# Attention by heads instead of by batch groups

### What does this kernel compute?

```python
kv = einsum('bhil,bhjl->bijhl', k_, v_)            # k = v = ctx, so kv is symmetric in i and j
y = irfft(rfft(kv, 512) * rfft(ssm_kernel, 512))[..., :L]
out = y + kv * D[None, None, None, :, None]
out = einsum('bijhl,bhil->bjhl', out, q_)          # q = layernorm(x)
x = x + out
xf = layernorm(x).reshape(-1, 256)
combine = two best of softmax(xf @ w_gate), their weights through softmax again
x = x + sum_e combine[:, e] * (gelu(xf @ W1[e] + b1[e]) @ W2[e] + b2[e])
```

### What was edited?

The work on attention goes by heads. A head's 16 batches x 8 dimensions lie on the 128 partitions, and a group of four heads (all batches) feeds the experts. The products of dimensions are now the stationary operand of the convolution, and the Toeplitz matrix moves. The sum over i of Y_ij q_i is written as q_j times the sum of Y_ij over i, plus the sum of Y_ij (q_i - q_j). The first part is the slot d = 0, convolved from k_j times the total over the dimensions. In the second part the product for the pair j, j + d serves row j with a plus sign and row j + d with a minus sign; constant matrices of +1 and -1 (`gather`) do this on TensorE for d = 1 to 3. For d = 4 every pair stands twice already, and a plain sum does. The shifted q come from a round trip through memory: q is stored twice in a row and read back shifted. The loops are unrolled. The logits have rows on the output's partitions.

```diff
-            def convolve(g, s, first=False):
...
-                    nc.tensor.matmul(yp[:, 0:2 * n], toep[:, h, 0:P], k, start=True, stop=False)
-                    nc.tensor.matmul(yp[:, n:2 * n], toep[:, h, P:2 * P], k[:, 0:n],
-                                     start=False, stop=True).then_inc(y_ok, 1)
+            def convolve(h, first=0, last=ND):
+                for d in range(first, last):
+                    n = ND * h + d
+                    u = n // 2
+                    if n % 2 == 0:
+                        after(pe, z_ok, u - 1)
...
+                    o = y_ps[u % 2][:, (n % 2) * L:(n % 2 + 1) * L]
+                    k = kv[:, h % KVR, d].rearrange("p c i -> p (c i)")
+                    nc.tensor.matmul(o, k[:, 0:P], toep[:, h, :], start=True, stop=False)
+                    m = nc.tensor.matmul(o[:, P:L], k[:, P:2 * P], toep[:, h, 0:P], start=False, stop=True)
...
+            def fold(h):
...
+                pe.wait_ge(z_ok, units_after(h, 3))
+                after(pe, x2_ok, h)
+                o = f_ps[:, (h % 2) * L:(h % 2 + 1) * L]
+                for d in range(1, ND - 1):
+                    m = nc.tensor.matmul(o, gather[:, d - 1, :], z[:, h % ZR, d, :], start=d == 1, stop=d == ND - 2)
+                m.then_inc(fold_ps, 1)
...
+            def spread_q(h):
+                sp.wait_ge(xn_ok, h + 1)
+                for r in range(2):
+                    sp.dma_start(scratch[h, :, r * DH:(r + 1) * DH, :], qx[:, h % QR, 0, :]).then_inc(spilled, 16)
+                sp.wait_ge(spilled, 32 * (h + 1))
+                src = bass.AP(tensor=scratch.tensor, offset=scratch[h, 0, 1, 0].offset,
+                              ap=[[2 * DH * L, B], [L, DH], [1, (ND - 1) * L]])
+                sp.dma_start(qx[:, h % QR, 1:ND, :].rearrange("p d l -> p (d l)"), src).then_inc(far_in[h % QR], 16)
...
+            def times_q(u):
...
+                dve.wait_ge(y_ok, u + 1)
+                zo = 2 * u % (ND * ZR) * L
+                qo = 2 * u % (ND * QR) * L
+                nc.vector.tensor_tensor(z_flat[:, zo:zo + 2 * L], y_ps[u % 2][:], qx_flat[:, qo:qo + 2 * L],
+                                        ALU.mult).then_inc(z_ok, 1)
...
+            def residual(h):
+                dve.wait_ge(fold_ps, h + 1)
+                dve.wait_ge(sum_ok, h + 1)
+                nc.vector.tensor_tensor(x_sb[:, h, :], x_sb[:, h, :], f_ps[:, (h % 2) * L:(h % 2 + 1) * L],
+                                        ALU.add).then_inc(x2_ok, 1)
+                stats_2(h)
...
+            def difference(h):
+                pool.wait_ge(far_in[h % QR], 16 * (h // QR + 1))
+                q = qx[:, h % QR, 1:ND, :]
+                near = bass.AP(tensor=q.tensor, offset=qx[:, h % QR, 0, :].offset, ap=[q.ap[0], [0, ND - 1], [1, L]])
+                nc.gpsimd.tensor_tensor(q, q, near, ALU.subtract).then_inc(qd_ok, 1)
+            def plain(h):
+                xs = x_sb[:, h, :]
+                pool.wait_ge(z_ok, units_after(h, 0))
+                nc.gpsimd.tensor_tensor(xs, xs, z[:, h % ZR, 0, :], ALU.add).then_inc(near_ok, 1)
+                pool.wait_ge(near_ok, h + 1)
+                pool.wait_ge(z_ok, units_after(h, ND - 1))
+                nc.gpsimd.tensor_tensor(xs, xs, z[:, h % ZR, ND - 1, :], ALU.add).then_inc(sum_ok, 1)
...
             def logits(g):
...
+                    for c in range(NC):
+                        nc.tensor.matmul(o, xh[:, c, tok], wgr[:, c].rearrange("p r e -> p (r e)"),
+                                         start=c == 0, stop=False)
+                    for c in range(NC):
+                        m = nc.tensor.matmul(o[:, 0:E], xl[:, c, tok], wgr[:, c, 0, :],
+                                             start=False, stop=c == NC - 1)
```

More of the change, by code:

```diff
@@ L38, with chunk_of, units_after @@
 EULER = 2.718281828459045
+HG = 4
+NG = H // HG
+TOK = HG * P
+RING = 4
+KSLOTS = 8
+KVR = 3
+QR = 4
+ZR = 2
+LOW_POOL = 4
+QD_DVE = 2
+CHUNKS = ((0, 1), (1, 2), (2, 4), (4, 8), (8, 12), (12, 16))
+def chunk_of(h):
+    return next(i for i, (a, b) in enumerate(CHUNKS) if a <= h < b)
+def units_after(h, d):
+    return (ND * h + d) // 2 + 1
 def block_kernel(nc, x, k_src, toep_src, d_src, wgate, w1, b1t, w2, b2, out):
@@ new lines, in block_kernel @@
+        lexp = sb("lexp", [P, HG, E])
+        lsum = sb("lsum", [P, HG])
+        lrec = sb("lrec", [P, HG])
+        rest = sb("rest", [P, HG, E])
+        second = sb("second", [P, HG])
+        exp2 = sb("exp2", [P, HG])
+        raw2 = sb("raw2", [P, HG])
+        eq = sb("eq", [P, HG, E])
+        eqr = sb("eqr", [P, HG, E])
+        first = sb("first", [P, HG])
+        tdif = sb("tdif", [P, HG])
+        texp = sb("texp", [P, HG])
+        tden = sb("tden", [P, HG])
+        tw = sb("tw", [P, HG, 2])
@@ L164, in block_kernel @@
         xn_ok = sem("xn_ok")
-        xnT_ps = sem("xnT_ps")
-        qx_ok = [sem(f"qx_ok{i}") for i in range(2)]
+        qd_ok = sem("qd_ok")
+        qd_dve = sem("qd_dve")
+        ksum_ok = sem("ksum_ok")
         kv_ok = sem("kv_ok")
@@ L222, in _ @@
         def _(sp):
[L223 to L240, removed]
@@ L251, in _, with store @@
+            def store(h):
+                sp.wait_ge(out_ok, h + 1)
+                sp.dma_start(rows_x(out, h), x_sb[:, h, :]).then_inc(stored, 16)
+            load_k(0)
+            load_toep(0)
+            load_k(1)
+            load_toep(1)
+            load_x(2)
+            load_k(2)
+            load_toep(2)
+            spread_q(0)
+            spread_q(1)
+            load_x(3)
+            load_k(3)
+            spread_q(2)
+            spread_q(3)
+            load_toep(3)
             for c in range(NC):
@@ L257, in _ @@
             sp.dma_start(b2_sb[:], b2).then_inc(w_in, 16)
[L258 to L266, removed]
+            for h in range(HG, HG + QR):
+                spread_q(h)
+                if h == HG:
+                    load_x(4)
+                if h == HG + 1:
+                    load_toep(4)
+            load_k(4)
+            load_x(5)
+            load_toep(5)
+            for t in range(NG):
+                for h in range(HG * t + 2 * HG, min(HG * t + 3 * HG, H)):
+                    spread_q(h)
+                    if h == 2 * HG:
+                        load_k(5)
+                for h in range(HG * t, HG * (t + 1)):
+                    store(h)
+            sp.wait_ge(stored, 16 * H)
         @block.tensor
@@ new lines, in combine_T, with spread @@
+            def combine_T(g):
+                pe.wait_ge(route, (g + 1) * ROUTE)
+                for t in range(HG):
+                    m = nc.tensor.transpose(sp_ps[:, t * P:(t + 1) * P],
+                                            comb2[:, t].rearrange("p a r -> p (a r)"), ident[:])
+                m.then_inc(cT_ps, 1)
+            def spread(g, e, banks=1):
+                if g == 0 and e == 0:
+                    pe.wait_ge(pickr_ok, 1)
+                pe.wait_ge(cT_ok, g + 1)
+                if e >= banks:
+                    pe.wait_ge(hw_ok, g * E + e - banks + 1)
+                nc.tensor.matmul(last_sp[e % banks][:], pickr[:, e, :], cT[:], start=True, stop=True).then_inc(cb_ok, 1)
@@ L480, in _ @@
-            with nc.tensor.Fori(1, G - 1) as t:
-                iteration(t, True, True, True)
-            iteration(G - 1, True, True, False)
-            last_group(G - 1)
+            pe.wait_ge(ident_ok, 1)
+            convolve(0)
+            convolve(1)
+            fold(0)
+            convolve(2)
+            fold(1)
+            convolve(3)
+            fold(2)
+            fold(3)
+            convolve(4)
+            normed_T(0)
+            for t in range(NG - 1):
+                h = HG * t + HG
+                logits(t)
+                convolve(h + 1)
+                fold(h)
+                up(t, 0)
+                up(t, 1)
+                convolve(h + 2)
+                combine_T(t)
+                up(t, 2)
+                fold(h + 1)
+                spread(t, 0)
+                up(t, 3)
+                spread(t, 1)
+                convolve(h + 3)
+                spread(t, 2)
+                up(t, 4)
+                spread(t, 3)
+                up(t, 5)
+                fold(h + 2)
+                spread(t, 4)
+                up(t, 6)
+                spread(t, 5)
+                up(t, 7)
+                fold(h + 3)
+                spread(t, 6)
+                if h + 4 < H:
+                    convolve(h + 4, 0, 2)
+                spread(t, 7)
+                if h + 4 < H:
+                    convolve(h + 4, 2)
+                down(t, 0, range(E))
+                normed_T(t + 1)
+                for tile in range(1, HG):
+                    down(t, tile, range(E))
@@ new lines, in _ @@
+            t = NG - 1
+            logits(t)
+            for e in range(6):
+                up(t, e)
+            combine_T(t)
+            spread(t, 0, 2)
+            spread(t, 1, 2)
+            for e in range(2, E):
```

(195 more changed lines are left out.)

914 lines of the change are left out of this document (307 added, 607 removed).

### What does the profiler show before the change?

The page is one execution under the profiler, slowest core; times in us unless marked ns, Lnnn a source line. Parts: engine busy times, 40 slices in busy tenths (PEclk is TensorE's granted clock), DMA queues, the critical chain, the costliest instruction groups (busy, mean ns, idle before and its releaser), DMA issues.

```text
span 237.1 us, 3509 instructions
## 1 busy us (share of the span) xinstructions
PE 204.3 (86%) x1048; PEld 154.6 (65%) x1048; DVE 187.9 (79%) x466; ACT 87.1 (37%) x160; POOL 129.5 (55%) x153
## 2 busy tenths in 40 slices
PE   0197666494989999989999999899999999999995
PEld 0074445262856568959766679688776797866784
DVE  5889998999888998998949989998479873723711
ACT  2270603130244374622243574141444363355500
POOL 6884887697545787625435994546345620307000
PEclk9999999959799999999999999999999999999999
DMA  6999120020002000000140000001000000100011
GB/s 226 373 347 292 38 66 0 3 68 0 0 0 66 6 0 0 3 0 24 66 133 0 0 0 0 0 1 65 25 0 0 0 4 22 44 22 3 0 44 44
DMA packets 9900, 11.77 MB, mean 50 GB/s; under 512 B 1120, under 2 KB 8352, under 8 KB 9888
## 3 DMA queue, kind: packets, MB, share of 16 engines
q1 hardware_dynamic: 9360, 11.10, 14.4%
q10 hardware_dynamic: 528, 0.52, 0.7%
HBM read 9.52 MB, written 2.10 MB: 49 GB/s over the span
## 4 chain that ended last, share of the span: by engine, by line
PE 43%; DVE 36%; issue 9%; POOL 6%; ACT 3%; DMA 2%; DVEq 1%; ACTq 0%; POOLq 0%
DVE z L657 10%; PE m_ps L274 6%; DVE z L640 5%; PE m_ps L275 5%; PE m_ps L276 5%; PE y_ps L300 4%; DVE z L647 4%; DVE st L610 4%; PE ob_ps L331 3%; POOL z L921 2%; DVE xl L787 2%; PE y_ps L301 2%; PE tr_ps L274 2%; PE ob_ps L274 2%; PE tr_ps L367 2%
## 5 line engine op out<-in xcount | busy, mean ns | idle before, releaser
L300 PE MATMUL y_ps<-kv,toep 128*128 128x320 f32 x128 | 51.1, 483 | 8.9 <-DVE z L647 7.8
L657 DVE TENSOR_TENSOR z<-z 128x512 f32<-128x512 f32 x64 | 50.1, 788 | 0.1
L921 POOL TENSOR_TENSOR z<-z 128x128 f32<-128x128 f32 x32 | 19.8, 620 | 42.8 <-DVE z L657 42.8
L914 POOL TENSOR_TENSOR kv<-kx 128x640 f32<-128x640 f32 x32 | 41.8, 1309 | 0.0
L762 DVE TENSOR_TENSOR hw<-hg,ob_ps 128x512 f32<-128x512 f32 x32 | 21.2, 680 | 17.2 <-PE ob_ps L331 15.0
L526 ACT ACTIVATE hg<-m_ps,b_sb 128x512 f32<-128x512 f32 x32 | 21.9, 696 | 32.9 <-PE m_ps L276 32.9
L640 DVE TENSOR_TENSOR z<-y_ps,qx 128x320 f32<-128x320 f32 x64 | 30.8, 481 | 4.0 <-PE y_ps L301 3.2
L301 PEld LDWEIGHTS y_ps<-kv,toep 128*128 128x128 f32 x128 | 26.0, 203 | 11.6 <-issue 2.4
L300 PEld LDWEIGHTS y_ps<-kv,toep 128*128 128x128 f32 x128 | 21.8, 202 | 16.7 <-issue 7.6
L532 ACT CAST hh<-hw 128x512 fp32r<-128x512 f32 x32 | 19.6, 627 | 28.5 <-DVE hw L762 28.4
L301 PE MATMUL y_ps<-kv,toep 128*128 128x160 f32 x128 | 29.2, 311 | 0.0
(11 more groups left out here) (124 smaller groups left out, 409.1 us busy)
## 6 DMA issues: line engine op xcount, KB each, us to landing
kx<-k SPq DMA_DIRECT2D x8, 384.0 KB, 3.1
toep<-ssm SPq DMA_DIRECT2D x4, 512.0 KB, 8.5
out<-x_sb SPq DMA_DIRECT2D x16, 128.0 KB, 1.7
x_sb<-x SPq DMA_DIRECT2D x1, 1024.0 KB, 12.7
hw<-w SPq DMA_DIRECT2D x2, 512.0 KB, 11.5
hg<-w SPq DMA_DIRECT2D x1, 1024.0 KB, 5.2
x_sb<-x ACTq DMA_DIRECT2D x1, 512.0 KB, 4.0
x_sb<-x SPq DMA_DIRECT2D x1, 512.0 KB, 7.3
```

The lines of the kernel that those rows point to most:

```text
L300: nc.tensor.matmul(yp[:, 0:2 * n], toep[:, h, 0:P], k, start=True, stop=False)
L657: nc.vector.tensor_tensor(zz[:, :, 0:n], zz[:, :, 0:n], zz[:, :, n:2 * n], ALU.add).then_inc((fold1, fold2)[k], 1)
L914: nc.gpsimd.tensor_tensor(dst, near, far, ALU.mult).then_inc(kv_ok, 1)
L921: nc.gpsimd.tensor_tensor(zz[:, :, 0:8], zz[:, :, 0:8], zz[:, :, 8:16], ALU.add).then_inc(fold3, 1)
```

### How long did it take before?

| what | value |
|---|---|
| median time of 3 runs | 240.97 us |
| span of the profiled execution | 237.1 us |
| TensorE busy | 204.3 us (86%) |
| VectorE busy | 187.9 us (79%) |
| GpSimd busy | 129.5 us (55%) |
| ScalarE busy | 87.1 us (37%) |
| chain that ended last | PE 43%, DVE 36%, issue 9%, POOL 6% |

### What was predicted before the run?

TensorE was taken to bound the steady part, but not the stretch before the first routing transposes. From 241 us, 4 more in the loop, 13 less at the start and 3 less at the tail gave 229 us, range 217 to 245.

### Faster or slower?

The edit cost 15.0% of the run time.

The changed kernel takes 276.69 us (median of 4 runs, 272.82 to 280.32), the kernel before 239.91 us (median of 4). The ratio is 1.150, with a 95% interval of 1.139 to 1.160: 37 us slower, where 12 us faster had been forecast. The profiled execution has a span of 278.2 us (237.1 us before). Some executions of one kernel are slow, with a lower clock granted to TensorE: the profiled one of the changed kernel is such (280.32 us, mean clock 0.888, where the other three had 0.901 to 0.913), so stages are compared between traces, and ratios and the times of the experiments are taken from the other executions alone (276.68 us for the changed kernel).

What follows compares the result with a forecast made beforehand.

Steps and rivals of the forecast that it cites:

- TensorE's work: Convolution keeps 1.69 ns per column, about 52 us; the constant fold adds 48 products of 0.43 us each, 21 us.
- The feared way: In the convolution, weight loads do not hide behind 128-column passes: 0.83 instead of 0.65 us per pair, +14 us.
- The net of 8 us more work: TensorE gains some 8 us of work after transposes (about 8 us) and most old logit products (about 5 us) go.
- VectorE is relieved by about 75 us: VectorE loses folds of 50.1 us and does products with q as 40 full tiles, not 128 short ones.
- The step that failed first: At the start, four heads by 45 us and first routing transposes near 56 us, 13 us earlier.
- GpSimd's 6.5 us per head: On GpSimd, pairs, difference and sum cost about 6.5 us a head, which then paces the start.
- The second half of that step: From four heads by 45 us to the first routing transposes near 56 us.
- 2 us more per group: TensorE's added work stays on the loop's path: +6 us over three cycles, less about 2 for the third.
- The strongest way to a slower kernel: Weight loads do not hide (+14 us) and q's trip eats the start's gain: about 249 us; slower had chance 0.18.
- One reading behind the forecast: From the profile before: from about 12 to 59 us VectorE shows 8 or 9 while TensorE is at 4 to 7.

### Why was the prediction wrong?

The main cause: the change puts a new road between the normalised q and the product that frees TensorE's banks, a write to memory, a read back, and a subtraction of 1024 columns on GpSimd per head (the difference of q). With both the trip and GpSimd's subtractions taken out the kernel took 247.8 us; with them 276.7 us. That is 28.9 of the 36.8 us by which the change is slower. Either alone gives back less: 11.1 us without the trip, 12.7 us without the subtractions.

- TensorE's work: the cost of the convolution and of the fold (the sums with constant matrices) was priced rightly, and the outcome did not hang on it. It was said that the convolution keeps its columns at 1.69 ns each and that a fold product takes 0.43 us. The trace shows 0.65 us per pair of 384 columns, which is the same rate, and a fold of three products in 1.30 us (24.05 to 25.35 us, when the next product begins). The feared way, weight loads that do not hide behind 128 columns, did not occur. The net of 8 us more work was wrong: TensorE's busy time less what it lost to the clock went from 199.5 to 192.5 us. The fold's work is still on the path in part: two of its three products left out gave back 7.6 us.
- That VectorE is relieved by about 75 us was too much: its busy time fell by 187.9 - 154.4 = 33.5 us. The folds went, and the products with q shrank as forecast, to 26.8 us. But the old products and folds, groups of 30.8, 22.0 and 50.1 us, kept VectorE busy for 90.4 and not for 102.9 us, for their records overlap at the ends; 63.6 us went with them. Left out was what came in: the sums of k for d = 0 5.1 us, diagonals 6.5 instead of 3.5 us, two differences 2.5 us, a subtraction of weights that had been GpSimd's 2.3 us. And GpSimd held it up: without GpSimd's subtractions alone, VectorE's unchanged program was busy for 12.2 us less. Some 5 us are not accounted for.
- The step that failed first was the start: four heads by 45 us and the routing transposes near 56 us, 13 us earlier than before. Four heads by 45 us would have been no gain by themselves, for in the kernel before the scale of the second normalisation, the sign that the first group's attention is done, began at 45.23 us too; the 13 us had to come from the stretch behind it. GpSimd's 6.5 us per head was a good figure (6.31 us without the trip; by the rate of 1309 ns per 640 elements alone it would be 5.8 us), and without the trip that scale did begin at 45.24 us. But the trip had no term of its own, only a place in the story of a slower kernel. It takes 12.7 us from q to its shifted copy for head 2, GpSimd stands 11.3 us in front of that copy because the difference comes next in its program, and the scale began at 54.44 us.
- The second half of that step was worse: from four finished heads to the routing transposes 11 us were allowed, where the kernel before had taken 23.7 us. It took 89.0 - 54.4 = 34.6 us, and 34.7 us without the trip. In TensorE's program the convolutions of two further heads, a fold and two experts stand ahead of these transposes. The convolutions wait for differences of q on GpSimd and for products that VectorE does among its subtractions of weights. With VectorE's statistics put behind two of these products the stretch took 31.0 us, and without trip and subtractions 29.3 us. That the rest comes from the fixed order of the programs is read from them and was not tried.
- The loop was held to be bound by TensorE, with 2 us more per group. Its two full bodies (the experts of one group and the convolutions of four later heads) grew by 9.2 and 7.2 us. Taken from TensorE's busy time, idle time and clock in the second body: work at full clock 47 us (48 us before), idle 7.2 us (1.8 us), and 3 us lost to the lower clock (none). Work thus did not grow; the waits did. With a single wait removed by another order the kernel took 273.6 us, and with a second PSUM bank for the routing weights that TensorE spreads over partitions as well 272.5 us: TensorE's waits moved to the next place where it hands over to VectorE. With GpSimd's subtractions out, the bodies were 5.3 and 4.1 us shorter.
- The price of a wait was left out altogether. Behind waits TensorE ran at the lower clock (1.2 GHz): in the profiled executions some 22 us of its busy time were lost in that way against 5 us before, 17 us of the 41.1 us between them. It comes with the waits and goes with them, so it is not a second cause beside them: without trip and subtractions the mean clock was 0.945 instead of 0.888. The Trainium skill, page "TensorE: Matmul & The Clock Gate", section "Part 1: The HAM clock gate", gives the two levels of 1.2 and 2.4 GHz and says that an idle array is gated; the trace agrees on both: in a wait of 4.4 us the granted clock fell to 0.50, and the same two passes took 1.22 us behind a wait and 0.60 us before it.

The strongest way to a slower kernel that was named, 249 us, had weight loads that do not hide (14 us) and a trip that eats the gain at the start (13 us) as its reasons. By these terms it would be 229 + 14 + 13 = 256 us. The trip was the right part in it, with too small a size. One reading behind the forecast was also too plain: TensorE was not at 4 to 7 tenths in all slices from 12 to 59 us, for two of the eight show 9.

What stays open: some 8 us remain when trip and subtractions are gone. In that run the third body and the end together are 2.8 us longer than before (70.6 against 67.8 us), the other two bodies 3.9 and 3.1 us, each still with a wait of 4.2 or 3.1 us for products that stand behind statistics. TensorE's work at full clock is 192 us there, 7 us less than before, while it idles 10 us more and loses 8 us more to the clock; so what is left is waiting. Which step makes it wait, and how much of it is the fold's work, was not tried there.

### What carries over to other kernels?

Price every new step between a producer and the instruction that frees a buffer by its whole road (issue, write, read, subtraction), and by what stands in front of it in the fixed programs of the engines, before counting what the change takes off an engine. Before a gain is booked on a milestone, look when the old kernel reaches the same milestone. When GpSimd gets longer instructions on SBUF, add their length to VectorE's instructions of two SBUF operands beside them. When TensorE's work stays the same and the kernel is tightly interleaved, look at its longest waits and at the granted clock behind them; a wait of 4.4 us was followed here by some 5 us of work at half speed, so that it cost more than its length.

### What was not expected of the hardware?

- A VectorE instruction of two SBUF operands that starts while GpSimd works on 1024 columns lasts until GpSimd is done: 2.44 us behind a subtraction and 2.47 us behind a product, instead of 0.68 us, while the 40 products with one operand in PSUM stayed between 0.674 and 0.692 us. Small instructions are held as well: GpSimd's scale of 128x4 took 2.99 instead of 1.02 us behind a subtraction of VectorE.
- Behind a wait of 4.4 us TensorE's granted clock was 0.50 for about 5 us of work.
- A write of 256 KB and a read of 512 KB through memory took 8.6 us for head 0 from the issue at 6.66 us to the difference at 15.22 us, and 10.9 us for head 2 (19.51 to 30.40 us) beside other loads.
